# First graph layer in four column ranges between the one-hot windows, the counts' rest on DVE, and four gather buffers in the last loop

**Profiler page.** One profiled execution on the slowest core, in us unless ns is written; L12 is line 12 of the kernel. 1 busy time (PEld: TensorE's weight loads), 2 busy tenths in 40 slices (PEclk: granted clock), 3 DMA queues, 4 the chain that ended last, 5 costly groups with the idle time before them and its releaser, 6 DMA issues.

```text
span 1784.3 us, 26072 instructions
## 1 busy us (share of the span) xinstructions
PE 1542.4 (86%) x6457; PEld 824.5 (46%) x6458; DVE 935.4 (52%) x2791; ACT 295.4 (17%) x593; POOL 443.5 (25%) x307
## 2 busy tenths in 40 slices
PE   3879999989996792899799708999999999999994
PEld 1436366554445461446454404444444444544452
DVE  7654431032334565532775685666666656666662
ACT  0431210010001120210110101222222222222221
POOL 0000000000000351000610004555555545545553
PEclk8767879999996796998799958999999999999997
DMA  7000000001005345201000154788787898997786
GB/s 234 24 1 1 1 18 31 0 25 37 33 0 193 114 142 180 70 24 43 1 1 0 69 194 113 171 247 232 196 241 177 247 318 235 303 268 193 190 219 109
DMA packets 141007, 218.50 MB, mean 122 GB/s; under 512 B 11011, under 2 KB 81498, under 8 KB 140603
## 3 DMA queue, kind: packets, MB, share of 16 engines
q1 hardware_dynamic: 112604, 148.67, 25.2%
q0 software_dynamic: 28352, 69.16, 17.7%
HBM read 178.14 MB, written 45.83 MB: 126 GB/s over the span
## 4 chain that ended last, share of the span: by engine, by line
PE 72%; DMA 10%; DVE 9%; issue 5%; SPq 1%; DVEq 1%; ACT 1%; POOL 0%; POOLq 0%
PE ps L1665 16%; PE ps L1581 14%; PE ps L1681 10%; PE ps L1513 7%; DMA T<-layer_norm_rows,W 7%; PE ps L1593 6%; PE ps L1784 3%; PE ps L1649 3%; PE ps L1560 2%; PE ps L1673 1%; PE ps L1640 1%; DMA W<-in_wq 1%; PE ps L1545 1%; DVE H L1176 1%; PE ps L1824 1%
## 5 line engine op out<-in xcount | busy, mean ns | idle before, releaser
L1665 PE MATMUL ps<-AT,T 128*128 x872 | 394.0, 595 | 0.1
L1665 PEld LDWEIGHTS ps<-AT,T 128*128 128x128 f32 x872 | 157.8, 191 | 157.8 <-issue 157.8
L610 POOL DMA_INDIRECT T<-layer_norm_rows,W x111 | 183.2, 1651 | 178.3 <-DVE W L984 143.0
L1681 PE MATMUL ps<-AT,T 128*128 x432 | 203.3, 593 | 0.0
L964 DVE TENSOR_TENSOR T<-W 125x1280 bf16<-125x1280 bf16 x112 | 167.1, 1492 | 0.0
L1581 PE MATMUL ps<-W,XNT 128*125 128x512 f32 x320 | 139.4, 592 | 0.2 <-DVE XNT L1381 0.2
L638 POOL DMA_INDIRECT layer_norm_rows<-T,W x54 | 85.7, 1587 | 147.2 <-DVE T L1001 143.7
L638 POOL DMA_INDIRECT out<-T,W x54 | 85.8, 1588 | 145.4 <-DVE T L1001 145.4
L1784 PE MATMUL ps<-H 125*125 125x500 f16 x207 | 90.6, 524 | 31.4 <-DVE H L1176 30.4
L1175 DVE TENSOR_SCALAR H<-H,X 125x125 f16<-125x125 f16 x207 | 52.7, 255 | 98.5 <-PE ps L1784 84.1
L1649 PEld LDWEIGHTS ps<-ident,T 128*128 128x128 f32 x504 | 60.5, 143 | 88.2 <-DMA T<-layer_norm_rows,W 48.6
(11 more groups left out here) (348 smaller groups left out, 2069.1 us busy)
## 6 DMA issues: line engine op xcount, KB each, us to landing
AT<-in_w SPq DMA_DIRECT2D x192, 512.0 KB, 6.0
layer_norm_rows<-XN SPq DMA_DIRECT2D x20, 250.0 KB
W<-in_w1e SPq DMA_DIRECT2D x8, 512.0 KB, 4.4
W<-in_w2e SPq DMA_DIRECT2D x8, 512.0 KB, 5.9
X<-in_x SPq DMA_DIRECT2D x10, 250.0 KB
XN<-expert_rows SPq DMA_DIRECT2D x10, 250.0 KB
out<-X SPq DMA_DIRECT2D x10, 250.0 KB
layer_norm_rows<-in_zeros_d SPq DMA_DIRECT2D x9, 256.0 KB, 5.6
```

The lines of the kernel that those rows point to most:

```text
L610: nc.gpsimd.indirect_dma_start(out=xg[j], out_offset=None, in_=m.rows, in_offset=bass.IndirectOffsetOnAxis(ap=m.idxg[j], axis=0)).then_inc ...
L1665: last = mm(p, xt_[j][:, k * 128:(k + 1) * 128], weights(e, k * m.width, m.width), start=(m.gated and k == 0), stop=(k == KD - 1))
L1681: last = mm(psum[B_Y[j]][:, :], htb[j][:, c * 128:(c + 1) * 128], weights(e, KD * m.width + c * D, D), start=(c == 0), stop=(c == 1))
```

**Old kernel.**

- median of 3 runs: 1794.47 us (1785.4 to 1804.02)
- profiled execution: 1786.11 us, its span 1784.3 us
- TensorE (PE) busy: 1542.4 us, 86%
- DVE busy: 935.4 us, 52%
- ScalarE (ACT) busy: 295.4 us, 17%
- GpSimd (POOL) busy: 443.5 us, 25%
- share of TensorE in the chain that ended last: 72%

**Computes.**

```python
xn = _layernorm(x)
def sage_conv(x, src, dst, Wl, bl, Wr):
    summed = jax.ops.segment_sum(x[src], dst, num_segments=N_NODES)
    cnt = jax.ops.segment_sum(ones, dst, num_segments=N_NODES)
    return summed / jnp.maximum(cnt, 1.0)[:, None] @ Wl.T + bl + x @ Wr.T
h = relu(sage_conv(xn, src, dst, Wl0, bl0, Wr0))
h = relu(sage_conv(h, src, dst, Wl1, bl1, Wr1))
alpha = softmax(einsum('bhnc,hc->bhn', q, w_q) * SCALE)      # q, k, v: xn by w_qkv
global_q = einsum('bhn,bhnc->bhc', alpha, q)                 # then the same for k
u = global_k[:, :, None, :] * v
mix = einsum('bnc,dc->bnd', u_flat, w_proj) + b_proj + q_flat
x = x + h + mix
...
# last part: 64 experts, 8 per node, each silu(x @ w1) * (x @ w3) @ w2, times a gate
```

**Modification.** The first layer is computed in four column ranges of 350, 350, 350 and 200 (before: three of 500, 500 and 250). For a finished range, counts, neighbour sums and now also the `h1` products are put between windows; the last ranges stay behind them. The rest of the counts is a subtraction on DVE (`keep_rest`) in place of a TensorE product and a second ScalarE copy. The input's layer norm and the head map stand ahead of the first window (before: after window 0). The attention's context is taken with the 8-column side as the stationary operand and turned after that. The product of the two weights stands around the hidden layer's scale, with both weights loaded after the last neighbour sum. The last loop has four gather buffers, gathers four blocks ahead, and does four blocks per turn.

```diff
+CG = [(0, 350), (350, 350), (700, 350), (1050, 200)]
-AHEAD = 3
+AHEAD0, UNROLL0, AHEAD1, UNROLL1 = 3, 2, 4, 4
...
-for w_, items in ((1, [("lw", 0), ("turn", 0, 0), ("turn", 0, 1)]),
...
-                  (20, [("count", 1)]), (22, [("agg0", 0, 1)]), (24, [("agg0", 1, 1)])):
+for w_, items in ((0, [("turn", 0, t) for t in range(4)] + [("lw", 0)]),
+                  (1, [("turn", 0, t) for t in range(4, NT)] + [("logit", 0, 0)]),
+                  (2, [("logit", 0, 1), ("logit", 0, 2)]),
+                  (4, [("alpha", 0)]), (5, [("ctx", 0, 0)]), (6, [("ctx", 0, 1)]),
+                  (7, [("ctxt", 0)]),
+                  (8, [("glob", 0), ("count", 0)]),
+                  (9, [("agg0", 0, 0), ("agg0", 1, 0)]),
+                  (10, [("lw", 1), ("agg0", 2, 0)]),
+                  (11, [("logit", 1, 0), ("agg0", 3, 0)]),
+                  (12, [("logit", 1, 1), ("h1", 0, 0)]),
+                  (13, [("logit", 1, 2), ("h1", 1, 0)]),
+                  (14, [("h1", 2, 0)]),
+                  (15, [("alpha", 1), ("h1", 3, 0)]),
+                  (16, [("count", 1), ("ctx", 1, 0)]),
+                  (17, [("ctx", 1, 1), ("agg0", 0, 1)]),
+                  (18, [("ctxt", 1), ("agg0", 1, 1), ("agg0", 2, 1)]),
+                  (19, [("glob", 1), ("agg0", 3, 1)]),
+                  (20, [("h1", 0, 1)]),
+                  (21, [("h1", 1, 1)]),
+                  (22, [("h1", 2, 1), ("count", 2)]),
+                  (23, [("h1", 3, 1), ("agg0", 0, 2)]),
+                  (24, [("agg0", 1, 2), ("agg0", 2, 2)])):
     FILL[w_] += items
-AFTER = [("count", 2), ("agg0", 2, 1), ("agg0", 3, 1), ("countcol",)] + [("agg0", k, 2) for k in range(4)]
+AFTER = ([("agg0", 3, 2)] + [("h1", o, 2) for o in range(KD)] + [("count", 3)] + [("agg0", k, 3) for k in range(KD)]
+         + [("countcol",)] + [("h1", o, 3) for o in range(KD)])
...
+            sp.wait_ge(product_done, pr.done(("agg0", KD - 1, NG - 1)))
+            sp.dma_start(wvproj[1], wview(wprojt)).then_inc(L["wproj"], 16)
+            sp.dma_start(wvproj[0], wview(wv)).then_inc(L["wv"], 16)
...
+                        pool.wait_ge(m.x_turned, i * u + (b + m.ahead + 1 - m.deep + CREDIT))
+                        gather(m, (b + m.ahead) % m.deep)
...
-                nc.scalar.activation(first16[w % 2], psum[w % 4][0:NP, 0:WD * NT], ACT.Copy).then_inc(window_copied, 1)
-                copy_window(w, atv).then_inc(window_copied, 1)
-                if w:
-                    copy_rest(w - 1)
+                nc.scalar.activation(atv[:, :, w * WD:(w + 1) * WD],
+                                     psum[w % 4][0:NP, 0:WD * NT].rearrange("p (n t) -> p t n", t=NT), ACT.Copy
+                                     ).then_inc(window_copied, 1)
...
+            def keep_rest(w):
+                dve.wait_ge(window_copied, w + 1)
+                at = slice(w * WD, (w + 1) * WD)
+                V.tensor_tensor(atl[:, :, at], psum[w % 4][0:NP, 0:WD * NT].rearrange("p (n t) -> p t n", t=NT),
+                                atv[:, :, at], ALU.subtract).then_inc(rest_copied, 1)
+
+            norm(xraw, 1, wait_x=True)
...
+            head_map(0)
...
                 if w >= 1:
+                    keep_rest(w - 1)
                     for item in FILL[w - 1]:
                         consume(item)
...
+                    for t in range(c * NT // 2, (c + 1) * NT // 2):
+                        last = mm(p[0:8, :], alpha[:, t, :], XN[0:NP, t, :], start=(t == 0), stop=(t == NT - 1),
+                                  skip_group_check=True)
...
-                    for k in range(KD):
-                        for t in range(NT):
-                            last = mm(p[:, k * 8:(k + 1) * 8], XN[0:NP, t, k * 128:(k + 1) * 128], alpha[:, t, :],
...
+            def hidden_product(o, c):
+                c0, cn = CG[c]
...
+                for k in range(KD):
+                    mm(p[:, 0:cn], x4[1][:, k, o * 128:(o + 1) * 128], XNT[:, k, c0:c0 + cn], start=(k == 0), stop=False)
+                for k in range(KD):
+                    last = mm(p[:, 0:cn], x4[0][:, k, o * 128:(o + 1) * 128], mean[:, k, 0:cn], start=False,
+                              stop=(k == KD - 1))
...
+            mix_weights(0)
+            mix_weights(1)
             pe.wait_ge(top_ready, 1)
             nc.tensor.transpose(bank(("top",))[0:1, 0:128], top, ident[:, :]).then_inc(product_done, 1)
+            mix_weights(2)
             pe.wait_ge(dve_used, pr.used(("top",))[1])
             mm(bank(("spread",))[:, 0:1], ones_row, toprow, start=True, stop=True).then_inc(product_done, 1)
+            mix_weights(3)
```

More of the change, by code:

```diff
@@ L126, in __init__ @@
         self.ew_in = [sem(f"{name}_ew_in{i}") for i in range(WSETS)]
-        self.gathered = [sem(f"{name}_gathered{j}") for j in range(2)]
+        self.gathered = [sem(f"{name}_gathered{j}") for j in range(len(xg))]
 FILL = {w: [] for w in range(NW)}
-for w_, items in ((1, [("lw", 0), ("turn", 0, 0), ("turn", 0, 1)]),
[L133 to L137, removed]
[3 rows of a table removed]
-    FILL[w_] += items
@@ L157, in plan_products @@
         for item in items:
[L158 to L162, removed]
-    for k in range(KD):
[L164 to L167, removed]
+            if item[0] != "ctx" or item[2] == 0:
+                pr.add(key_of(item), "act" if item[0] in ON_ACT else "dve")
+    for key in (("wmix", 0), ("wmix", 1), ("top",), ("wmix", 2), ("spread",), ("wmix", 3)):
+        pr.add(key, "dve")
     for t in range(NT):
@@ L172, in plan_products @@
             pr.add(("agg1", k, c), "dve")
-    for k in range(KD):
-        pr.add(("wmix", k), "dve")
     for t in range(NT):
@@ L444, in gps_kernel @@
                  chosen=T2[0:NP, 1920:2240].bitcast(BF16), earlier=T2[0:NP, 2240:2560].bitcast(BF16),
-                 **tables((W[1], 512), E1, BLOCKS1), **small_of(W[3], 600))
+                 xg=xg + [XN[:, i, :] for i in range(2)], ahead=AHEAD1, unroll=UNROLL1,
+                 **tables((W[1], 512), E1, BLOCKS1), **small_of(W[3], 600, 4))
         g1 = [H1[0:NP, i * 640:(i + 1) * 640] for i in range(8)]
@@ L610, in gather @@
                 nc.gpsimd.indirect_dma_start(
-                    out=xg[j], out_offset=None, in_=m.rows,
+                    out=m.xg[j], out_offset=None, in_=m.rows,
                     in_offset=bass.IndirectOffsetOnAxis(ap=m.idxg[j], axis=0)).then_inc(m.gathered[j], 16)
             def block_loop(m, rows_there):
-                for b in range(AHEAD):
+                for b in range(m.ahead):
                     pool.wait_ge(m.index_ready, b + 1 + CREDIT)
@@ L641, in block_loop @@
                         ).then_inc(m.scattered[j], 16)
-                pairs = pair_count(pool, m)
+                groups = group_count(pool, m)
                 for j in range(2):
-                    pool.wait_ge(m.scattered[j], pairs * 16 + 16)
-                pool.wait_ge(m.gathered[0], pairs * 16 + 32)
-                pool.wait_ge(m.gathered[1], pairs * 16 + 16)
+                    pool.wait_ge(m.scattered[j], groups * (8 * u) + 16)
+                for j in range(m.deep):
+                    pool.wait_ge(m.gathered[j], groups * (16 * u // m.deep) + 16 * len(range(j, m.ahead, m.deep)))
             def fill_routes(m):
@@ L739, in block_loop @@
                 silu(0, 1 + CREDIT)
[L740 to L752, removed]
+                u = m.unroll
+                with act.Fori(0, group_count(act, m)) as i:
+                    for b in range(u):
+                        move_h(b % 2, i * u + (b + 1 + CREDIT))
+                        silu((b + 1) % 2, i * u + (b + 2 + CREDIT))
+                        move_x(b % 2, i * u + (b + 3 + CREDIT))
             def turned_tile(ln, t):
@@ L773, in _ @@
                         turned_tile(0, item[2])
[L774 to L781, removed]
+                    elif item[0] == "h1":
+                        hidden_cols(item[1], item[2])
+                for a in range(2):
+                    if w and ("logit", a, NC - 1) in FILL[w - 1]:
+                        soft(a)
                 if LOW_AT <= w < LOW_AT + 5:
@@ L786, in _ @@
                                              ).then_inc(x16_ready, 1)
[L787 to L794, removed]
+            for item in AFTER:
+                if item[0] == "h1":
+                    hidden_cols(item[1], item[2])
             act.wait_ge(scale_ready, 1)
@@ L1116, in head_map, with additive @@
                 last.then_inc(map_ready, 1)
-            def additive(a, part):
+            def additive(part, a, c=None):
                 if part == "lw":
@@ L1136, in additive @@
                 elif part == "ctx":
+                    if c == 0:
+                        return
                     p = take(dve, ("ctx", a))
+                    V.tensor_copy(ctxr, p[0:8, :]).then_inc(dve_used, 1)
+                elif part == "ctxt":
+                    p = take(dve, ("ctxt", a))
```

(28 more changed lines are left out.)

298 lines of the change are left out of this document (161 added, 137 removed), and 2 rows, old and new, of the table FILL.

**Estimate beforehand.** TensorE was taken as the engine that ends last, though not tight. Minus 55 us behind the windows, plus 7 in them (first part minus 48) and minus 3 in the loop: 1794 less about 50, 1745 us, range 1720 to 1772.

**Effect.** The edit saved 1.2% of the run time.

The changed kernel took 1772.28 us as the median of 4 runs (1770.72 to 1774.11), the kernel before 1797.08 us (1785.4 to 1804.02): a ratio of 0.9876, with a 95% interval of 0.985 to 0.9901. It is 25 us, 1.2%, faster, where 50 us were forecast.

The account below looks back on a forecast made before the run.

Parts of the forecast that it names:

- stretch of one-hot windows: First part, between windows: TensorE takes on 45 us, saves 16 to 18 and 13, fills 8 idle; plus 7 us.
- gain of the last loop: Last loop: deeper buffers win most of 8.4 us of gather waits, a fourth block costs about 4; minus 3 us.
- first-layer products come in: Between windows: 700 of 1250 first-layer columns move there, 37.8 of 67.43 us.
- more neighbour sums: Between windows: about 7 us of the gathering left over behind the windows moves there too.
- rest's products go: Between windows: TensorE gives up 25 subtractions of 0.52 us, 13 us.
- contexts become shorter: Between windows: most of two 16.87 us contexts goes, each then about 8 us with the turn; 16 to 18 saved.
- TensorE's idle time: Between windows: 8 of 45 us idle filled, only part because DVE now subtracts and the norm only moves its gap.
- the norm's gap: Before the change, TensorE idles 14.9 us around the input norm, nearly all in one gap.
- the clock did not fall: Rival, in the windows: starved one-hots keep TensorE's clock low, windows take 60 us longer, not 7; about 1798 us.
- The norm's place: At the start: the input norm only moves its gap ahead of the one-hots.
- Behind the windows: From windows to second layer: 37.8 us of products and about 7 of gathering leave, weight product saves 11; 55 us less.
- a fourth block found ahead of the loop: Before the last loop: finding a fourth block costs about 4 us.

Follow-up runs that it names:

- the kernel without a rest: The changed kernel without any taking of the counts' rest, the second table set to zero once by GpSimd: 1772.38 us.

**Why the prediction was right in its direction and wrong in its sum.**

**The way was right, the sum was twice too large.** 50 us were forecast, 25 measured. The stretch of one-hot windows was forecast far too short and the gain of the last loop far too small. That the sum came out half right is luck: the loop's unforeseen gain stands in for part of what the windows lost.

**The term that failed: the windows.** The forecast let the stretch of one-hot windows grow by 7 us. It grew by 33 to 41 us in three traces, from 267 us to 300 to 308 us. That is the main cause: the first layer ended at 361.2 us where it ended at 361.9 us before, and the second layer began only 7 us sooner (428.3 for 435.6 us), where 48 were forecast. The new first part alone, with the old loop, took 1785.9 us against 1796.8 us. Term by term, in us (two traces of the changed kernel):

| | forecast | windows to 308.0 | windows to 299.7 |
|---|---|---|---|
| first-layer products come in | +38 | +42.9 | +42.9 |
| more neighbour sums | +7 | +14.3 | +11.8 |
| rest's products go | -13 | -8.5 | -8.5 |
| contexts become shorter | -17 | -10.2 | -13.2 |
| TensorE's idle time | -8 | +9.5 | +9.5 |
| other items | 0 | +5.2 | +2.3 |
| one-hots, recorded busy time | 0 | -12.2 | -12.1 |
| sum | +7 | +41.0 | +32.7 |

**The step that failed: the savings, not the price of the products.** The forecast added up TensorE's work and took everything but the first-layer products to make the windows 31 us shorter (7 us of sums more, 13, 17 and 8 us less). With all first-layer products put behind the windows, these ended at 284.4 us: 16 to 18 us later than with the old first part, where 23 us sooner follow from the forecast even with no idle time filled. The products themselves then cost 24 to 26 us on the same chip, less than the 38 us forecast and than their 43 us of work. They are worth their place: the second layer began 11 to 13 us sooner with them between the windows than with all of them behind.

**Idle time was no room.** 8 us of TensorE's idle time were to be filled; it rose from 34.5 to 44.0 us. The forecast read 45 us of idle time there, but 14 us of it stood ahead of the first window, where no item can go (the prediction took this for the norm's gap), 10 us were the wait for the norm, and only some 20 us were short waits for one-hots. These lie inside a window's one-hots, between one product and the next, and a fill cannot go there either. A fill lies between two windows; in it DVE makes as many one-hots as there are buffers, three, and then stands still, so DVE's wait for TensorE grew from 84 to 110 us. And the new list asks for results that DVE takes one window later: 17 us of waits inside the fills, which the forecast put at nothing. A list without such neighbours took the waits in the fills down to 9 us, but those for one-hots rose by as much, to 43 us of idle time in all: the waits only moved. They fell when DVE's subtraction no longer stood ahead of its results, to 35 and 39 us in the two runs told below.

**The savings inside the windows were smaller than counted.** The 13 us for the rest's products were one row's 0.52 us times 25; they took 8.5 us in all. The contexts were counted at 0.70 us per product of 512 columns, but that was a mean over products of 500 and 250 columns: at the full granted clock such a product took 0.88 us, so 20 of them an estimated 17.6 us. Some unchanged items and the sums took longer than their rows of before, partly at the lower clock: 32 products of one kind took 6.97 us at a granted clock of 0.50, where 3.68 us at 0.92 were recorded before. In the changed kernel's trace 20 products of 350 columns took 5.73 us in one fill, at a granted clock of 0.52, and 3.08 us in a later one, at 1.00. The Trainium skill ("TensorE: Matmul & The Clock Gate", section "The HAM clock gate") names two levels, 1.2 and 2.4 GHz. The trace agrees nearly, with a factor of 1.86. Over the whole stretch the clock did not fall, though: the mean granted clock was 0.74 before and 0.86 to 0.88 after, and the one-hots were recorded 12 us shorter.

**The rest on DVE was no saving.** With it put back on TensorE, the kernel took 1759.7 us against 1762.4 us, which these runs cannot tell apart, and TensorE's idle time fell to 35 us, as before the change. So it had cost 7 us as products and cost 7 to 9 us of TensorE's waits as DVE's subtraction, which stands ahead of results that TensorE waits for. Moved behind those results, it left 39 us of idle time in place of 44, and 1757.0 us.

**The norm's place was called neutral and was not.** Put behind the first window again, with the new list, the kernel took 1778.0 us and the second layer came 10 to 15 us later: the transposes then wait for the norm.

**Behind the windows the forecast was nearly right.** 55 us less were counted, 48.7 measured. 4 of the missing us are the weight product: it filled the wait for the maximum, but not the 7 us behind the turn to rows in which TensorE waits for ScalarE and then DVE.

**The loop was mis-sized: 3 us forecast, 15 in the traces, 17 in the times.** The new loop on the old first part took 1779.6 us against 1796.8 us. The forecast read 8.4 us of gather waits as all that could be won. Even in that execution the row said too little: the loop was 15 us longer than without such waits, while the weight loads ahead of those products showed 44.5 us of waiting for gathers, and the end of a product is modelled. Nor did every execution have this row: a second trace of the old loop took 683.9 us for 679.8 us. The mechanism was the forecast's: with GpSimd's request put one block later again, buffers and turns unchanged, TensorE waited for gathers once more, the loop took 684 us for 665 us, and the kernel 1789.2 us. The 4 us charged for a fourth block found ahead of the loop did not appear: from the table of blocks to the loop's first product it is the same 15.4 us in both traces.

**What to carry to other kernels.**

Idle time is room only where an instruction can be put. Before moving work into waits, look what each wait stands for: the start, one other instruction, or a loop of hand-overs through a few buffers, where no item of a list can go. Here a turn of the hand-over took 1.4 us with three pairs of buffers and with two, so fewer pairs meant more turns, and the kernel took 1814 us; whether more than three would help was not run. And when work leaves an engine that seems to be the bound, ask what the other engine now does ahead of the result that the first one waits for.

To price a move, run the change without it as well. Here that run showed that the products put between the windows paid, and that the rest of the change had lengthened the windows.

A wait for memory in one profiled execution is a sample: the loop took 679.8 to 684.3 us in three traces with such waits and 664.5 to 666.1 us in sixteen without, so 8.4 us in one row of waits understated it.

**What was not expected of the hardware.**

GpSimd's clearing of a table held up DVE. In the kernel without a rest, GpSimd and DVE at the start (start us, us, engine, line, what):

```profile
10.39 10.59 POOL L616 MEMSET AT<- 125x12500 f16 x1
10.57 10.51 DVE L1080 TENSOR_SCALAR T<-T 125x160 f32<-125x160 f32 x1
...
21.12 2.85 DVE L1082 SCALAR_TENSOR_TENSOR T<-T 125x160 f32<-125x160 f32 x8
```

The same DVE instruction takes 0.24 us in the changed kernel. It begins just after the clearing and ends with it, on another tile. The Trainium skill ("SBUF — State Buffer", section "SBUF: two separate sides") says that GpSimd and some operations of DVE, those in a 2-port mode among them, share a port pair as an exclusive lock, held for the whole instruction. The trace agrees, with 10.51 us for 0.24; that this instruction ran in such a mode is not shown.

The other surprise is the spread: one program of the changed kernel ended its windows at 299.7, 301.0 and 308.0 us in three executions, the first two on different chips. TensorE's idle time was 43.9, 43.2 and 44.0 us, so the difference lies in how long the same products were recorded, at mean granted clocks of 0.88, 0.87 and 0.86.
